# A two-layer-norm transformer block: the first stage's loads and value matmuls reordered, the row normalisation after the output projection moved to ScalarE, and the windowed attention's context matmuls split by columns

### What does this kernel compute?

```python
# x: (8, 2048, 1024)
def outer_attn(h):                       # full attention, 16 heads of 64, 3D rope
    q, k, v = h @ Wq + bq, h @ Wk + bk, h @ Wv + bv
    q, k = rope3d(q), rope3d(k)
    return softmax(q @ k.T / 8) @ v @ Wo + bo
def layer(x, l):                         # l = 0, 1; 8 heads of 64
    q, k, v = split(shift_token(x) @ wqkv[l])
    q, k = rotary_xpos(l2norm(q) * qs, l2norm(k) * ks)
    # each block of 512 queries sees its own block and the one before,
    # masked to i - 512 <= j <= i
    x = x + softmax(8 * q @ k.T, masked) @ v @ wo[l]
    h = layernorm(shift_token(x)) @ w1[l] + b1[l]
    a, g = split(h)                      # 2730 each
    return x + (a * gelu(g)) @ w2[l] + b2[l]
x = x + outer_attn(layernorm(x))
h = layernorm(x)
for l in range(2):
    h = layer(h, l)
out = x + h
```

### Which lines change?

First stage: the q and k weights of pair 0 are loaded first, the value weights (4 MB) only once x tile 3 is normalised, and the value matmuls run nine tiles behind the norm instead of three; the softmax bound of pair 0 is computed between value tiles, no longer behind the last. Output projection: the normalisation moves from DVE to ACT (bias and scale form) with two h0 buffers; x tiles 0 to 3 are loaded ahead, and the bias is added to them before the outer attention ends. Windowed attention: the context matmul of two heads becomes four matmuls with 64 weight columns each, two for v (head 0 into PSUM partitions 0 to 63, head 1 into 64 to 127) and two with a constant ones weight; the memset of ones in vi goes away, the two logarithms of 64 partitions become one of 128, and so do the two final multiplications. Three of the evictions take place a unit later in the order.

```diff
 def dve_ln1 / pe_ln1 / pool_ln1
-        V_ORDER = ([(t, 0) for t in range(4)] + [(t, 1) for t in range(4)]
-                   + [(t, h) for t in range(4, NT) for h in range(2)])
+        V_ORDER = [(t, h) for t in range(NT) for h in range(2)]
+        V_LAG = 9
         def pool_ln1(e):
+            pool_wqk(e, 0)
+            e.wait_ge(*h_rdy.at(3))
             for h in range(2):
                 for c in range(0, DC, 2):
                     e.dma_start(wvo[:, c:c + 2, h * 512:(h + 1) * 512],
...
-            pool_wqk(e, 0)
         def pe_ln1(e):
-            for t in range(NT + 4):
+            for t in range(NT + V_LAG):
...
-                if 3 <= t < NT + 3:
-                    pe_v(e, 2 * t - 6)
-                    pe_v(e, 2 * t - 5)
+                if t == NT + 6:
+                    pe_bound(e, 0)
+                n = 2 * (t - V_LAG)
+                if n >= 0:
+                    pe_v(e, n)
+                    pe_v(e, n + 1)
...
-            pe_bound(e, 0)
 def sp_oproj / pool_oproj / dve_oproj / act_oproj
-                        for t in range(3):
-                            sp_x_again(e, t)
                         e.wait_ge(*qk_out.at(7, 7))
                         e.wait_ge(*qk_nrm.at(7, 7))
+                        for t in range(4):
+                            sp_x_again(e, t)
                         sp_tables(e, 0)
             for t in range(NT):
-                if t + 3 < NT:
+                if 4 <= t + 3 < NT:
                     sp_x_again(e, t + 3)
                 e.wait_ge(*x1.at(t, 1))
                 e.dma_start(x1s_d[t * 128:(t + 1) * 128, :], XT[t % 4]).then_inc(*x1_st[t % 4].up(t, by=16))
+        def pool_x_bo(e, t):
+            e.wait_ge(*xo_ld[t % 4].at(t))
+            e.tensor_tensor(XT[t % 4], XT[t % 4], b_rep, ALU.add).then_inc(*xbo.up(t))
         def pool_oproj(e):
+            e.wait_ge(*bor.at("bo"))
+            for t in range(4):
+                pool_x_bo(e, t)
             e.wait_ge(*cx_mm.at(7, 3))
...
         def dve_oproj(e):
...
-                    e.tensor_scalar(h0, XT[(t - 1) % 4], bnm[:, (t - 1) % 2, 0:1],
-                                    rstd[:, (t - 1) % 2:(t - 1) % 2 + 1], ALU.subtract,
-                                    ALU.mult).then_inc(*h0_rdy.up(t - 1))
         def act_oproj(e):
...
+                    if t >= 2:
+                        e.wait_ge(*h0_tp.at(t - 2))
+                    e.activation(h0s[i], XT[t % 4], AF.Identity, bias=nmr[:, i:i + 1],
+                                 scale=rstd[:, i:i + 1]).then_inc(*h0_rdy.up(t))
 def pe_ictx / act_irecip / dve_ictx_scale
             for k, (kc, q0, n, col, w) in enumerate(parts):
+                first, final = m == FIRST_UNIT[s], m == LAST_UNIT[s] and k == len(parts) - 1
                 for h in range(2):
-                    i = e.matmul(CX[:, h * 512 + q0:h * 512 + q0 + n], vi[:, p, kc, h:h + 2, :].rearrange("p a d -> p (a d)"),
-                                 exps(M)[:, h, col:col + n],
-                                 start=m == FIRST_UNIT[s],
-                                 stop=m == LAST_UNIT[s] and k == len(parts) - 1)
+                    e.matmul(CX[64 * h:64 * h + 64, q0:q0 + n], vi[:, p, kc, 2 * h, :],
+                             exps(M)[:, h, col:col + n], start=first, stop=final)
+                for h in range(2):
+                    i = e.matmul(CX[64 * h:64 * h + 64, 512 + q0:512 + q0 + n], ones,
+                                 exps(M)[:, h, col:col + n], start=first, stop=final)
...
-            e.activation(rdi[0:64, :], CAi[64:128, :], AF.Ln).then_inc(*di_l.up(l, p, s, 0))
-            e.activation(rdi[64:128, :], CBi[0:64, :], AF.Ln).then_inc(*di_l.up(l, p, s, 1))
-            e.wait_ge(*di_l.at(l, p, s, 1))
+            e.activation(rdi, CBi, AF.Ln).then_inc(*di_l.up(l, p, s))
+            e.wait_ge(*di_l.at(l, p, s))
             e.activation(rdi, rdi, AF.Exp, scale=-1.0).then_inc(*di_r.up(l, p, s))
...
-            for h, c in ((0, CAi), (1, CBi)):
-                r = slice(64 * h, 64 * h + 64)
-                e.tensor_tensor(cxi[r, p, s * 512:(s + 1) * 512], c[r, :], rdi[r, :],
-                                ALU.mult).then_inc(*ci_out.up(l, p, s, h))
+            e.tensor_tensor(cxi[:, p, s * 512:(s + 1) * 512], CAi, rdi, ALU.mult).then_inc(*ci_out.up(l, p, s, 1))
...
+        EVICT = (5, 11, 15, 3)
 def pool_iattn
-            pool_vi_ones(e, l)
```

More of the change, by code:

```diff
@@ L240, in build_program @@
         qs_sb, qsr_sb, ks_sb, ksr_sb = [par[:, a:a + 2] for a in (152, 154, 156, 158)]
+        ones = SB("ones", [128, 64], BF16)
         eps5 = SB("eps5", [128, 1], F32); eps18 = SB("eps18", [128, 1], F32)
@@ L273, in build_program @@
         h0 = SB("h0", [128, 1024], F32, outer)
+        fourth = contextlib.ExitStack()
+        h0s = [h0, SB("h0b", [128, 1024], F32, fourth)]
+        fourth.close()
         CA = SB("CA", [128, 512], F32, outer); CB = SB("CB", [128, 512], F32, outer)
@@ L382, in sp_ln1 @@
             e.dma_start(par, dw["par"]).then_inc(*cst.up("par", by=16))
+            e.dma_start(cosO, dconst["cosO"]).then_inc(*cst.up("cos", by=16))
             e.wait_ge(*h_rdy.at(1))
-            e.dma_start(b_rep, dw["bv_rep"]).then_inc(*bvr.up("bv", by=16))
+            sp_x_tile(e, 5)
+            e.dma_start(sinO, dconst["sinO"]).then_inc(*cst.up("sin", by=16))
             e.wait_ge(*h_rdy.at(2))
-            sp_x_tile(e, 5)
-            e.dma_start(cosO, dconst["cosO"]).then_inc(*cst.up("cos", by=16))
-            e.wait_ge(*h_rdy.at(3))
             sp_x_tile(e, 6)
-            e.dma_start(sinO, dconst["sinO"]).then_inc(*cst.up("sin", by=16))
-            sp_x_tile(e, 7)
             e.dma_start(matsf, dconst["matsf"]).then_inc(*cst.up("matsf", by=16))
             e.dma_start(qks, dw["qks_rep"]).then_inc(*cst.up("all", by=16))
+            e.wait_ge(*h_rdy.at(3))
+            sp_x_tile(e, 7)
             for t in range(8, NT):
                 sp_x_tile(e, t)
-        V_ORDER = ([(t, 0) for t in range(4)] + [(t, 1) for t in range(4)]
-                   + [(t, h) for t in range(4, NT) for h in range(2)])
-        V_STEP = {th: n for n, th in enumerate(V_ORDER)}
+                if t == 11:
+                    e.dma_start(b_rep, dw["bv_rep"]).then_inc(*bvr.up("bv", by=16))
+        V_ORDER = [(t, h) for t in range(NT) for h in range(2)]
+        V_LAG = 9
         def dve_row_stats(e, ph, t, src):
@@ L410, in dve_row_stats @@
             e.bn_aggr(bnm[:, t % 2, :], bns[:, t % 2, :]).then_inc(*bst.up(ph, t))
[L411 to L414, removed]
+            e.wait_ge(*bst.at(ph, t))
+            e.tensor_scalar(nmean[:, t % 2:t % 2 + 1], bnm[:, t % 2, 0:1], -1.0, None, ALU.mult,
+                            ALU.bypass).then_inc(*bst.up(ph, t, "neg"))
         def act_row_rstd(e, ph, t):
@@ L420, in act_row_rstd @@
             e.wait_ge(*rlv.at(ph, t))
-            e.activation(rstd[:, t % 2:t % 2 + 1], lnv[:, t % 2:t % 2 + 1], AF.Exp,
-                         scale=-0.5).then_inc(*rrs.up(ph, t))
+            i = t % 2
+            e.activation(rstd[:, i:i + 1], lnv[:, i:i + 1], AF.Exp, scale=-0.5).then_inc(*rrs.up(ph, t))
+            e.wait_ge(*bst.at(ph, t, "neg"))
+            e.wait_ge(*rrs.at(ph, t))
+            e.activation(nmr[:, i:i + 1], rstd[:, i:i + 1], AF.Identity,
+                         scale=nmean[:, i:i + 1]).then_inc(*rrs.up(ph, t, "mean"))
+            e.wait_ge(*rrs.at(ph, t, "mean"))
         def dve_ln1(e):
+            e.memset(ones, 1.0).then_inc(*ini.up("ones"))
             e.memset(eps5, 1e-5).then_inc(*ini.up("eps5"))
@@ L427, in dve_ln1 @@
             e.memset(ln125, float(np.log(0.125))).then_inc(*ini.up("ln125"))
-            for t in range(NT + 5):
+            for t in range(NT + V_LAG + 2):
                 if t < NT:
@@ L440, in dve_ln1 @@
                         dve_qk_max(e, 0, j)
-                if 5 <= t < NT + 5:
-                    if t == 5:
+                n = 2 * (t - V_LAG - 2)
+                if n >= 0:
+                    if n == 0:
                         e.wait_ge(*bvr.at("bv"))
-                    dve_v_evict(e, 2 * t - 10)
-                    dve_v_evict(e, 2 * t - 9)
-            dve_bound(e, 0)
+                    dve_v_evict(e, n)
+                    dve_v_evict(e, n + 1)
+                if t == NT + 6:
+                    dve_bound(e, 0)
         def dve_v_evict(e, n):
@@ L517, in pe_ln1 @@
             e.wait_ge(*idl.at("idb"))
-            for t in range(NT + 4):
+            for t in range(NT + V_LAG):
                 s, r = divmod(t - 4, 4)
-                if r == 3 and s >= 0:
+                if r == 3 and 0 <= s < 4:
                     for j in (2 * s, 2 * s + 1):
@@ L844, in pool_oproj @@
                 pool_wqi(e, 0, h)
[L845 to L849, removed]
+            for t in range(1, NT + 3):
+                if 4 <= t < NT:
+                    pool_x_bo(e, t)
                 if t >= 3:
@@ L876, in pe_oproj @@
```

(61 more changed lines are left out.)

### Where does the old version spend its time?

The page is one execution under the profiler, slowest core; times in us unless marked ns, Lnnn a source line. Parts: engine busy times, 40 slices in busy tenths (PEclk is TensorE's granted clock), DMA queues, the critical chain, the costliest instruction groups (busy, mean ns, idle before and its releaser), DMA issues.

```text
span 2375.5 us, 32390 instructions; the slowest of 8 cores (2356.8 to 2375.5 us)
## 1 busy us (share of the span) xinstructions
PE 2120.9 (89%) x9936; PEld 852.7 (36%) x9936; DVE 1093.7 (46%) x1591; ACT 1158.3 (49%) x1409; POOL 731.4 (31%) x958
## 2 busy tenths in 40 slices
PE   4999999999997777778999999997777999999995
PEld 2422222222223422223444444442222344444443
DVE  3756666666636547757222222125666522222213
ACT  4489999999991237775222111014677422221100
POOL 1332222222205446651213311225664121321100
PEclk8999999999999899989999999999898999999996
DMA  8231110100026400021553455420003163545437
GB/s 212 37 54 23 25 26 14 23 14 14 18 76 159 134 9 10 6 41 25 86 89 60 79 74 78 99 36 10 10 5 54 28 103 56 89 77 79 79 60 256
DMA packets 64483, 144.17 MB, mean 61 GB/s; under 512 B 7488, under 2 KB 12096, under 8 KB 64320
## 3 DMA queue, kind: packets, MB, share of 16 engines
q0 software_dynamic: 45376, 84.95, 24.1%
q1 hardware_dynamic: 18944, 57.14, 8.0%
HBM read 201.83 MB, written 16.78 MB: 92 GB/s over the span
## 4 chain that ended last, share of the span: by engine, by line
PE 70%; DMA 9%; DVE 7%; issue 6%; ACT 6%; POOL 1%; DVEq 0%; SPq 0%; ACTq 0%; POOLq 0%
PE SC L1604 23%; PE CX L689 8%; PE CX L1695 6%; PE FL L575 6%; PE FL L1695 6%; PE SC L675 6%; PE FL L1008 3%; DMA x1s<-xt 3%; ACT E L728 2%; PE SC L972 2%; PE SC L512 2%; DMA out<-xr 2%; DMA wqk<-wq_t 2%; PE FL L1243 1%; DVE u L1035 1%
## 5 line engine op out<-in xcount | busy, mean ns | idle before, releaser
L1604 PE MATMUL SC<-hn,w 128*128 128x512 bf16 x2752 | 599.5, 380 | 8.9 <-DMA w<-w1g_t 4.8
L728 ACT ACTIVATE E<-SC,negB 128x1024 bf16<-128x1024 f32 x512 | 543.8, 1122 | 37.6 <-PE SC L675 32.8
L1604 PEld LDWEIGHTS SC<-hn,w 128*128 128x128 bf16 x2752 | 269.4, 98 | 337.1 <-issue 15.7
L1631 DVE SCALAR_TENSOR_TENSOR h<-SC,params,gg 128x512 bf16<-128x512 f32 (+1 forms) x176 | 132.1, 750 | 459.9 <-ACT gg L1615 450.4
L1615 ACT ACTIVATE gg<-SC,params 128x512 bf16<-128x512 f32 x168 | 115.3, 687 | 432.5 <-PE SC L1604 432.5
L689 PE MATMUL CX<-E,va 128*128 128x512 bf16 x1024 | 303.6, 381 | 1.7 <-DVE CB L753 0.9
L675 PE MATMUL SC<-qT,kT 64*128 64x512 bf16 x1024 | 200.7, 387 | 6.1 <-ACT E L728 2.0
L575 PE MATMUL FL<-hT,wqk 128*128 128x512 bf16 x512 | 182.0, 394 | 15.1 <-DMA wqk<-wq_t 15.1
L611 POOL TENSOR_TENSOR sq<-qraw 128x512 bf16<-128x512 bf16 x64 | 66.5, 1038 | 342.9 <-DVE qraw L586 342.9
L1695 PE MATMUL CX<-h,w 128*128 128x512 bf16 x704 | 156.4, 382 | 2.6 <-DMA w<-w_t 2.6
L1695 PE MATMUL FL<-h,w 128*128 128x512 bf16 x704 | 154.6, 379 | 0.0
(11 more groups left out here) (152 smaller groups left out, 2661.8 us busy)
## 6 DMA issues: line engine op xcount, KB each, us to landing
w<-w_t POOLq DMA_DIRECT2D x64, 352.0 KB, 5.7
w<-w1a_t POOLq DMA_DIRECT2D x84, 256.0 KB, 4.9
w<-w1g_t POOLq DMA_DIRECT2D x84, 256.0 KB, 4.4
ctxT<-x SPq DMA_DIRECT2D x16, 512.0 KB, 13.0
xt<-x SPq DMA_DIRECT2D x16, 512.0 KB, 4.7
x1s<-xt SPq DMA_DIRECT2D x16, 512.0 KB, 5.5
xr<-x1s SPq DMA_DIRECT2D x16, 512.0 KB, 5.6
out<-xr SPq DMA_DIRECT2D x16, 512.0 KB, 6.3
```

Source lines behind the costliest of these rows:

```text
L728: e.activation(E[n % 4], SC[n % 2], AF.Exp, bias=negB[:, g % 2:g % 2 + 1], scale=0.125).then_inc(*ex.up(g, n))
L1604: m = e.matmul(ps, w1[w1_slot(ms, k)][:, c * 128:(c + 1) * 128], hn[:, c, hf * 512:(hf + 1) * 512], start=c == 0, stop=c == 7)
L1631: e.scalar_tensor_tensor(h2[r, u, hf * 512:(hf + 1) * 512], SC[0][r, b], b1a_sb[r, l, u:u + 1], gg[n % 2][r, :], ALU.add, ALU.mult).then_i ...
```

### What were the times without the change?

| what | value |
|---|---|
| measured time, median of 3 | 2376.49 us |
| profiled execution: its own time / span of the slowest core (5) | 2377.05 us / 2375.5 us |
| PE / DVE / ACT / POOL busy | 2120.9 / 1093.7 / 1158.3 / 731.4 us |
| PE busy in the stretches 0-20, 20-40, 40-60 us | 3.04, 9.51, 14.55 us |
| DMA rate in the same stretches | 206, 242, 183 GB/s |
| windowed attention, 900-953 us: PE / DVE / ACT / POOL busy | 39.08 / 38.38 / 38.26 / 35.75 us of 53 |
| context matmuls of the windowed attention (L1188), all shapes, both layers | 102.6 us busy, 448 matmuls |

### What was expected?

Three stages, each with its own limit: arriving weights, then stores issued one after another in the output projection, then engines releasing each other in windowed attention. 2376.5 - 5 - 6 - 17 = 2348 us, range 2320 to 2382 us.

### Faster or slower?

New time over old: 0.989, so faster.

The kernel after took 2354.82 us (median of its timed runs), against 2377.11 us before. Some executions of these kernels are slower by some per cent, with the cores of one die at a lower granted clock, and one of 2584.83 us counts in that median; all figures from here on leave such executions out. The others of the kernel after, the profiled one among them, took 2348.65, 2349.71, 2350.13 and 2359.52 us, 2352.0 on average, and the four of the kernel before 2377.6 on average. The ratio of the two averages is 0.989, with a 95% interval of 0.986 to 0.992: faster by about 1.1%. The forecast was 2348 us, in a range of 2320 to 2382 us.

A forecast was written before the change was run, and what follows sets the result against it.

The forecast's parts named there:

- a small term: First stage: claimed to end near 117 instead of 122, 5 us less, bound included.
- A little under half of 42 us lies on the path, 17 us.: Windowed attention: 32 evictions each lose a logarithm of 0.63 us and a product of 0.69 us; 17 us gained.
- The 64-column halves run side by side.: Windowed attention, condition for the 17 us: two 64-column matmuls overlap as the 64-row pair does, which needs 0.39 us.
- The opposite case: Windowed attention: column halves don't overlap, 102.6 us of context matmuls double, about 2416 us; slower was given 0.17.
- The first stage ends 5 us earlier.: First stage: with small weights first PE's early stop goes, and the stage ends near 117 instead of 122 us.
- near 50 us: First stage: value matmuls wait until about 11 MB have come in at 206 to 242 GB/s.
- its work term: First stage, after the data wait: value matmuls, 32 times 1.73 us, and some 12 us of other work.
- The wait for the bound: End of first stage: PE stood still 2.85 us behind the bound; its removal is included in the 5 us.
- The output projection gives 6 us, at its start and tail, and nothing in its steady part.: Output projection: earlier start plus tail give about 6 us; stores stay one every 6 us, each after the last landed.

### Why was the prediction right, and which terms were off?

The forecast was 2348 us; the measured median was 2354.82 (single runs 2348.65 to 2359.52, 2352.0 on average). It said where the gain would lie, in the windowed attention, and why, and that part was right. The sign of a small term was wrong, and what was forecast too high elsewhere (11 us) was mostly made up by a cause in the windowed attention that the forecast did not price (7 us more than forecast there). That the total came so close is in part luck.

**The main cause.** The gain is made in the windowed attention: 230.1 + 232.7 us became 220.0 + 218.7, 24.1 us less. The kernel before with this part alone took 2355.2 to 2360.2 us, with 219.9 and 219.1 us in those stages. The cause is the shorter eviction (taking a finished context out of PSUM and dividing it by its denominators), one logarithm and one product for both heads, together with its place in the order. With these two taken back and the column-split matmuls kept, the stages took 232.9 and 232.5 us and the kernel 1.000 times the time before (0.999 to 1.001). With the two-part logarithm and product alone put back 15.5 us returned, with the old places alone 5.3.

**"A little under half of 42 us lies on the path, 17 us."** The mechanism was right and so was about the size. An instruction on 64 partitions takes the time of one on 128 (ACT 617 to 627 ns against 620, DVE 686 against 676), so 32 evictions lose 32 x (0.63 + 0.69) = 42 us of work. Of that 15.5 us is time with the evictions at their new places, and 26.7 - 5.3 = 21.4 us with them at their old ones; the 17 us lie between. What made the stage's gain larger than 17 us are the new places, which the prediction did not price at all. The two act together: both taken back cost 26.7 us, and each alone 15.5 and 5.3, so the old places cost more (11.2 us) where the eviction is long. What the places do shows in PE's wait for DVE's sine product, which stands ahead of the norm of the next head pair's queries and keys: in layer 0, as the median of the cores, 26.8 us before, 15.1 with only the places taken back and 9.6 in the kernel after. With only logarithm and product taken back it stays at 9.6, and DVE's wait for ACT's reciprocal grows instead, from 9.1 to 14.6 us. Why the two cost more together than apart was not tried further.

**"The 64-column halves run side by side."** The prediction made this its condition. Right, though the row that it leaned on was one of row halves. Two with 512 streamed columns take 0.41 us where two full ones take 0.59, and all four of a part 0.62. This is the split by output partitions of which the Trainium skill, "TensorE: Matmul & The Clock Gate", section "Why this matters for your kernels", says that it runs about as concurrent as the one by rows; for three 32-column tiles it gives 2.38x. This trace agrees in kind, and shows two 64-column tiles only. "TensorEngine Tiling (Array Packing)" of the Trainium skill, section "Restrictions", says that column tiling turns fast weight load off. In this case's traces one load of 128x64 took 106 ns (median) and one of 128x128 before 97 ns, so a load with half the columns is no shorter, which fits the page; that the mode is the reason no run shows. Two of them overlap, and the pair is through in 0.11 us. The opposite case that was named, 2416 us with the matmuls doubled, did not occur. Its 102.6 us was also a sum over groups that overlap: merged, the same 448 matmuls were busy for 92.2 us.

**"The first stage ends 5 us earlier."** Wrong in sign: the first score came at 127.1 us, 4.9 later than before (122.2). The step that failed is the start of the value matmuls, "near 50 us", worked out from 11 MB and the rate of DMA. It did not look at when the value weights are issued: at 22 us, behind tile 3's norm, in place of 1.6 us. They then shared the DMA engines with x and came in pieces until 60.8 us, when some 13.7 MB had come in (228, 256 and 201 GB/s in the stretches of 20 us). PE waited 9.3 us for them, and its granted clock was 0.86 from 60 to 80 us, where before it was 1.00. Without that wait for tile 3, and with the lag of nine tiles kept, the value matmuls began at 54 us, the first score came at 122.1 us and the kernel took 2347.3 us (ratio 0.986, 0.985 to 0.988). From there to the first score it took 68.9 us on the core that was read, and the forecast had 67: its work term was right.

**The wait for the bound**, 2.85 us at the end of the first stage that the forecast took off, does go, and something is gained behind it: before, PE ran at a granted clock of 0.57 from 122 to 130 us, the lower of its two levels, 1.2 GHz, for most of that, after it at 1.00 in the first 8 us of scores. The outer attention took 584.5 us in place of 586.0: 584.5 in each of the five kernels with the bound worked out between value tiles, and 586.0 to 586.6 in the three with it at the end. This gives back 1.5 to 2.1 of the 4.9 us. With the new order or the old one the times, 2348.7 to 2359.5 and 2352.6 to 2353.4 us, can't be told apart, but the stages can: the first score came at 127.1 to 129.3 us in four kernels with the new order and the late weights, and at 122.2 to 124.8 in three with the old.

**"The output projection gives 6 us, at its start and tail, and nothing in its steady part."** Right in place, too large: 106.4 us became 102.9, and 102.2 to 102.9 in all six kernels with the new projection. As the median of the cores the first store is issued 4.7 us sooner after the last score (15.2 us in place of 19.9), and the tail is 0.6 us shorter. From the first store to the last it took 80.2 us in place of 78.5, since each store is still issued only after the last has landed; so the normalisation moved to ACT shortens nothing there that can be seen. The first store took 8.53 us to land on the core that was read, and the second was issued 9.07 us after it, before 6.42 us: this eats up part of the earlier start. That the earlier start comes from the bias added ahead is argued from the chain, where that addition stood in front of the first sum, and was not tried by itself.

**Sum.** Forecast: -5 - 6 - 17 = -28 us. By stage: +4.9 - 1.5 - 3.5 - 24.1, and +0.2 in all the rest, gives -24.0; measured -22.3 between the medians and -25.6 between the averages.

### What carries over to other kernels?

- Two instructions on 64 partitions each that could be one on 128 cost double. Lay out matmul results (here by splitting the weight's columns) so that both heads' denominators fill the 128 partitions. Where engines release each other in turn, not all of the work saved is time: here 15.5 or 21.4 of 42 us, depending on where in the order the work stood. The order itself is worth a try: two of four evictions a unit later gave 5.3 us more, and 11.2 with the long eviction.
- When a load is moved behind another, count from its issue to its last piece, not only the bytes ahead: four megabytes issued 20 us later moved the stage's end by 5 us, though the DMA engines were busy beyond 50 us either way.
- Don't add the busy times of groups that overlap; read the timeline from the first start to the last end.

### What did the runs show of the hardware that was not expected?

- Cores 4 and 5 of the profiled execution of the kernel after ran the value projection of layer 0 at a lower granted clock (core 4: 0.81 from 819 to 875 us) while core 0 had 1.00 in its own from 812 to 860 us, and the six other cores show no 0.81 anywhere, those on the same die neither. This lies between the clock's two levels, 1.2 and 2.4 GHz (0.50 and 1.00). The matmuls of the two came at 2.10 us for eight instead of 1.73, and the stage took 70.9 and 72.2 us where the other cores took 62.0 to 62.7; the change leaves this projection as it was. That is the likely source, not shown by a run, of the distance between 2359.5 us and the other runs' 2348.7 to 2350.1.
- Behind the bound's wait of 2.85 us, and a stretch before it in which PE was busy for 4.15 of 7 us, its granted clock was 0.57 for 8 us. In the kernel after, PE was busy up to 127.9 us and had 1.00 there, with 1.16 us of idle time ahead of the first score.
- The four matmuls with 64 columns in a part took 0.62 us where the two full ones took 0.59, so the split itself was nearly free.
